# The keys' stabiliser moved into the free columns of the maxima's banks, without a diagonal matrix, and waits that others imply left out

## The diff under test

The transpose of `mxk` goes into columns 384 to 508 of bank 2, just ahead of the second `dash` of the step, and is followed there by a reduction on VectorE just ahead of the second maxima. The values are then handed out with `stab` itself, broadcast along its free axis, as the stationary matrix, and the identity as the moving one, into columns 384 to 431 of bank 1, ahead of the third `dash`; `stabd` and the operation that made it are gone. The three operations that make `off` move from the head of the second step of a group to places between other VectorE work of the first. In both stages waits that another wait implies are left out, or made only in some steps or outside the loop. The diff below leaves out further hunks of the last kind (ScalarE's waits in both stages, and single waits of TensorE and VectorE in the expert stage) and most context.

```diff
-    stabd = sb("stabd", [G * HEADS, G * HEADS])
...
+    MB, NB = HALF, 256
 
...
         def expand_k(b, u, half):
-            if half == 0:
...
                 expand_k(t - KQ, j - KQ, 0)
-            if j == 0 and there(t - 4, BATCH):
-                if due(t - CT):
-                    with apart(pe, t - CT) as count:
-                        pe.wait_ge(d["cbd"], 1)
-                        pe.wait_ge(d["cbd"], count)
-                with apart(pe, 4 * t) as count:
-                    pe.wait_ge(d["max"], 1)
-                    pe.wait_ge(d["max"], count)
-                nc.tensor.transpose(B_C[0:G * HEADS, MB:MB + S], mxk[:, :, :].rearrange("p b h -> p (b h)"),
-                                    ident[0:S, 0:S]).then_inc(p["mxT"], 1)
             if there(t, BATCH):
...
-                    pe.wait_ge(a["z"], b)
-                if due(t - PJ):
-                    pe.wait_ge(a["rnT"], t - PJ if there(t - PJ - 1, BATCH) else BATCH)
+                if (j - Z) % G == 0:
+                    pe.wait_ge(g["off"], b + G)
                 for n, lo in enumerate((0, KB)):
...
-                if due(b):
-                    pe.wait_ge(d["rn"], b)
...
+            if j == 0 and there(t - 4, BATCH):
+                with apart(pe, 4 * t) as count:
+                    pe.wait_ge(d["max"], 1)
+                    pe.wait_ge(d["max"], count)
+                nc.tensor.transpose(B_M[1][0:G * HEADS, MB:MB + S], mxk[:, :, :].rearrange("p b h -> p (b h)"),
+                                    ident[0:S, 0:S]).then_inc(p["mxT"], 1)
             if there(t, BATCH):
                 dash(t, 1)
...
-                    pe.wait_ge(d["stab"], 2 * i - 1)
-                if j == 1 and there(t - 5, BATCH):
-                    pe.wait_ge(d["off"], 3 * i)
                 pe.wait_ge(g["kl"], b + 1)
-                if due(b):
+                if due(b) and (isinstance(b, int) or (j - CT) % 4 in (1, 2)):
                     pe.wait_ge(d["cbd"], b)
                 y = yk_all[:, bass.ds(b, 1), :, :].rearrange("p b r n -> p b (r n)")
...
             if there(b, BATCH):
-                pe.wait_ge(d["rn"], b + 1)
+                if isinstance(b, int):
+                    pe.wait_ge(d["rn"], b + 1)
                 pe.wait_ge(a["z"], t - Z + 1 if there(t - Z, BATCH) else BATCH)
-                if due(b):
-                    pe.wait_ge(a["rnT"], b)
                 for n in range(2):
                     last = nc.tensor.transpose(B_T[0:HH * NY, (2 + n) * S:(3 + n) * S],
                                                rn[(j - PJ) % 2][:, n * HH * NY:(n + 1) * HH * NY], ident[0:S, 0:S])
                 last.then_inc(p["rnT"], 1)
+            if j == 0 and there(t - 4, BATCH):
+                pe.wait_ge(d["stab"], i)
+                nc.tensor.matmul(B_M[0][0:S, MB:MB + G * HEADS], stab[:, :].broadcast_to([G * HEADS, S]),
+                                 ident[0:G * HEADS, 0:G * HEADS], start=True, stop=True).then_inc(p["stab"], 1)
             if there(t, BATCH):
                 dash(t, 2)
             if there(t - KQ, BATCH):
                 expand_q(t - KQ, j - KQ, 1)
             b = t - NU
             if there(b, BATCH):
-                pe.wait_ge(d["cbd"], b + 1)
-                pe.wait_ge(a["eq"], 2 * b + 2)
+                if isinstance(b, int):
+                    pe.wait_ge(d["cbd"], b + 1)
                 if due(b):
                     pe.wait_ge(d["rn"], b)
                 for n in range(HH):
...
                 pe.wait_ge(a["sq"], t + 1 if there(t, BATCH) else BATCH)
-                if due(b):
+                if due(b) and isinstance(b, int):
                     pe.wait_ge(d["h"], b)
                 for n in range(2):
                     last = nc.tensor.matmul(B_RAW[0:S, 0:DIM], rnT[(j - PJ) % 2][:, n, :], w_vo[:, n, :],
                                             start=(n == 0), stop=(n == 1))
                 last.then_inc(p["proj"], 1)
-            if j == 0 and there(t - 4, BATCH):
-                if there(t - CT, BATCH):
-                    pe.wait_ge(d["cbd"], t - CT + 1)
-                pe.wait_ge(d["stab"], 2 * i)
-                nc.tensor.matmul(B_C[0:S, MB:MB + G * HEADS], ones[0:G * HEADS, 0:S], stabd[:, :], start=True, stop=True)\
-                    .then_inc(p["stab"], 1)
-
         return step
 
...
         def maxima(t, j, i, c):
-            if c == 2 and j == 0:
-                if due(i):
...
                                  B_M[c % 2][0:S, 0:HALF].rearrange("p (h m) -> p h m", m=M), AX).then_inc(d["max"], 1)
 
         def step(t, j, i):
-            if j == 0 and there(t - 4, BATCH):
-                if due(i):
-                    dve.wait_ge(p["mxT"], i)
-                nc.vector.reduce_max(stab[:, :], B_C[0:G * HEADS, MB:MB + S], AX).then_inc(d["stab"], 1)
-                if due(2 * i - 1):
-                    dve.wait_ge(d["stab"], 2 * i - 1)
-                nc.vector.tensor_scalar(stabd[:, :], ident[0:G * HEADS, 0:G * HEADS], stab[:, 0:1], None, ALU.mult)\
-                    .then_inc(d["stab"], 1)
-            if j == 1 and there(t - 5, BATCH):
-                grp = bass.ds(t - 5, G)
-                if due(t - 5):
-                    dve.wait_ge(g["off"], t - 5)
-                nc.vector.tensor_scalar(off0[:, :, :], dg_all[:, grp, :], -0.5, LN_1E4, ALU.mult, ALU.add)\
-                    .then_inc(d["off"], 1)
-                if due(3 * i - 2):
-                    dve.wait_ge(d["off"], 3 * i - 2)
-                nc.vector.tensor_tensor(off[:, :, 0, :], off0[:, :, 0:HEADS], mx_all[:, grp, 0:HEADS], ALU.subtract)\
...
                 nc.vector.reciprocal(rden[u][:, :].rearrange("p (n w) -> p n w", w=2), num[:, :, :, NY]).then_inc(d["rden"], 1)
+            if j == 0 and there(t - 4, BATCH):
+                if there(t, BATCH):
+                    dve.wait_ge(p["dash"], 4 * t + 2)
+                else:
+                    dve.wait_ge(p["mxT"], i)
+                nc.vector.reduce_max(stab[:, :], B_M[1][0:G * HEADS, MB:MB + S], AX).then_inc(d["stab"], 1)
             if there(t, BATCH):
                 maxima(t, j, i, 1)
+            if j == 0 and there(t - 4, BATCH):
+                dve.wait_ge(d["dg"], t)
+                nc.vector.tensor_scalar(off0[:, :, :], dg_all[:, bass.ds(t - 4, G), :], -0.5, LN_1E4, ALU.mult, ALU.add)\
+                    .then_inc(d["off"], 1)
             b = t - BK
             if there(b, BATCH):
                 u = (j - BK) % 2
                 num = B_R[0:S, NB:NB + HH * RP].rearrange("p (n x) -> p n x", x=RP)[:, :, 0:2 * R1]\
                     .rearrange("p n (w r) -> p n w r", w=2)
                 dve.wait_ge(d["rden"], b + 1)
-                if due(b - 1):
-                    dve.wait_ge(p["rnT"], b - 1)
                 nc.vector.tensor_tensor(rn[u][:, :].rearrange("p (n w r) -> p n w r", n=HH, w=2), num[:, :, :, 0:NY],
                                         rden[u][:, :].rearrange("p (n w r) -> p n w r", w=2, r=1).broadcast_to([S, HH, 2, NY]),
                                         ALU.mult).then_inc(d["rn"], 1)
+            if j == 0 and there(t - 4, BATCH):
+                if due(3 * i - 2):
+                    dve.wait_ge(d["off"], 3 * i - 2)
+                nc.vector.tensor_tensor(off[:, :, 0, :], off0[:, :, 0:HEADS], mx_all[:, bass.ds(t - 4, G), 0:HEADS], ALU.subtract)\
+                    .then_inc(d["off"], 1)
             b = t - CT
             if there(b, BATCH):
                 dve.wait_ge(p["ctx"], b + 1)
-                if due(b - 1):
-                    dve.wait_ge(p["num"], b - 1)
                 for w in range(2):
                     rows = slice(64 * w, 64 * w + 64)
                     last = nc.vector.reduce_sum(cbd[(j - CT) % 2][rows, :, w * R1:(w + 1) * R1],
                                                 B_C[rows, 0:HH * 3 * R1].rearrange("p (n w r) -> p n r w", n=HH, w=3), AX)
                 last.then_inc(d["cbd"], 1)
+            if j == 0 and there(t - 4, BATCH):
+                if there(t, BATCH):
+                    dve.wait_ge(p["dash"], 4 * t + 3)
+                else:
+                    dve.wait_ge(p["stab"], i)
+                nc.vector.tensor_tensor(off[:, :, 1, :], off0[:, :, HEADS:2 * HEADS],
+                                        B_M[0][0:S, MB:MB + G * HEADS].rearrange("p (b h) -> p b h", b=G), ALU.subtract)\
+                    .then_inc(d["off"], 1)
             if there(t, BATCH):
                 maxima(t, j, i, 2)
                 maxima(t, j, i, 3)
...
                     pe.wait_ge(att_d["off"], 3 * NG)
-                pe.wait_ge(a["tile"], 3 * groups(i, j, SC) + 3)
-                pe.wait_ge(d["conv"], 3 * groups(i, j, SC) + 3)
+                if s == 0:
+                    pe.wait_ge(a["tile"], 3 * groups(i, j, SC) + 3)
+                    pe.wait_ge(d["conv"], 3 * groups(i, j, SC) + 3)
...
-                    pe.wait_ge(a["probT"], b)
                 for e in range(NE):
...
                 dve.wait_ge(d["rden"], m + 1)
```

(59 more changed lines are left out.)

## The program it belongs to

```python
def _L0_attn_ref(x, Wq, Wk, Wv, Wo, proj):
    def softmax_kernel(data, proj, is_query):
        data_normalizer = data.shape[-1] ** (-0.25)
        ratio = proj.shape[0] ** (-0.5)
        data_dash = jnp.einsum('bhsd,md->bhsm', data_normalizer * data, proj)
        diag = 0.5 * data_normalizer ** 2 * jnp.sum(data * data, axis=-1, keepdims=True)
        if is_query:
            stab = jnp.max(data_dash, axis=-1, keepdims=True)
        else:
            stab = jnp.max(data_dash, axis=(-2, -1), keepdims=True)
        return ratio * (jnp.exp(data_dash - diag - stab) + EPS)
    ...
    qp = softmax_kernel(q, proj, is_query=True)
    kp = softmax_kernel(k, proj, is_query=False)
    k_sum = jnp.sum(kp, axis=2)
    d_inv = 1.0 / jnp.einsum('bhsm,bhm->bhs', qp, k_sum)
    ctx = jnp.einsum('bhsm,bhsd->bhmd', kp, v)
    out = jnp.einsum('bhsm,bhmd,bhs->bhsd', qp, ctx, d_inv)
    return out.transpose(0, 2, 1, 3).reshape(B, S, DIM) @ Wo
...
h = _L0_tok_ref(x, ...)                        # (64, 20000) audio -> (64, 125, 192) tokens
h = h + _L0_attn_ref(_layernorm(h), ...)       # 12 heads of 16, 64 random features
h = h + _L0_ffn_ref(_layernorm(h), ...)        # 3 experts: causal attention over 125 tokens, gated mix
```

## Where the time went without the edit

| | before |
|---|---|
| device time, median of 3 | 694.77 us (693.33 to 694.78) |
| the profiled execution's own time | 694.79 us |
| its span in the trace | 693.0 us |
| PE busy | 635.3 us (92%) |
| PEld busy | 498.8 us (72%) |
| DVE busy | 563.9 us (81%) |
| ACT busy | 493.8 us (71%) |
| POOL busy | 302.3 us (44%) |
| chain that ended last, by engine | PE 48%, DVE 18%, issue 10%, ACT 8% |

### Its profile

How to read it: one execution, slowest core, us unless ns; L and a number is a source line. 1 busy time by engine, 2 the same in 40 slices (tenths; PEclk the granted TensorE clock), 3 DMA queues, 4 the chain that set the end, 5 groups by cost and what they waited for, 6 DMA issues and landing times.

```text
span 693.0 us, 20302 instructions
## 1 busy us (share of the span) xinstructions
PE 635.3 (92%) x5460; PEld 498.8 (72%) x5460; DVE 563.9 (81%) x1809; ACT 493.8 (71%) x1633; POOL 302.3 (44%) x513
## 2 busy tenths in 40 slices
PE   5899289999999999999988689999999999999996
PEld 2554136777777777777866568888888888888874
DVE  1689788999999999999967658878888888888653
ACT  3899117877777777777866447777777777777774
POOL 2234505666666666666675123333333333333220
PEclk9999656999999999999999989999999999999999
DMA  5420000000000000000000000000000000000001
GB/s 124 108 70 5 0 1 1 2 3 0 0 0 0 0 0 0 0 0 0 3 2 1 1 0 19 24 19 21 22 22 22 22 22 22 20 20 22 25 28 34
DMA packets 19829, 11.90 MB, mean 17 GB/s; under 512 B 10222, under 2 KB 19496, under 8 KB 19788
## 3 DMA queue, kind: packets, MB, share of 16 engines
q1 hardware_dynamic: 18848, 11.23, 6.0%
q10 hardware_dynamic: 940, 0.17, 0.2%
HBM read 5.15 MB, written 6.14 MB: 16 GB/s over the span
## 4 chain that ended last, share of the span: by engine, by line
PE 48%; DVE 18%; issue 10%; ACT 8%; POOL 1%; DVEq 1%; POOLq 0%; ACTq 0%
PE bank L725 7%; PE bank L843 7%; PE bank L831 4%; PE bank L1225 3%; PE bank L740 3%; PE bank L733 3%; ACT f_prob L1292 3%; PE bank L796 2%; DVE mxk L928 2%; PE bank L778 2%; PE bank L1176 2%; PE bank L816 2%; PE bank L1237 2%; PE bank L1202 2%; DVE f_q0c L1405 2%
## 5 line engine op out<-in xcount | busy, mean ns | idle before, releaser
L1045 POOL TENSOR_TENSOR kl<-kf,kh 125x768 f16<-125x768 f32 x64 | 105.1, 1642 | 9.4 <-POOL kh L1039 0.2
L1469 POOL TENSOR_TENSOR f_rstd<-f_vare,neg_half 125x1 f32<-125x1 f32 x64 | 35.4, 554 | 138.6 <-DVE f_vare L1379 138.6
L1292 ACT ACTIVATE f_prob<-bank,f_nmax 125x125 f32<-125x125 f32 x192 | 67.4, 361 | 18.5 <-DVE f_nmax L1373 18.5
L870 ACT ACTIVATE qf<-bank 128x375 f32<-128x375 f32 x128 | 62.2, 486 | 24.7 <-PE bank L740 24.4
L863 ACT ACTIVATE kf<-bank 125x384 f32<-125x384 f32 x128 | 63.0, 493 | 20.5 <-PE bank L733 19.6
L1039 POOL CAST kh<-kf 125x768 f16<-125x768 f32 x64 | 52.8, 824 | 55.7 <-PE bank L796 46.8
L928 DVE TENSOR_REDUCE mx_all<-bank 125x384 f32 (+1 forms) x128 | 69.3, 547 | 1.0 <-PE bank L725 0.4
L928 DVE TENSOR_REDUCE mxk<-bank 125x6 f32<-125x384 f32 x128 | 65.6, 553 | 4.2 <-PE bank L725 2.4
L843 PE MATMUL bank<-w_vo,rnT 84*125 84x192 f32 x256 | 58.0, 350 | 1.1 <-ACT rnT L912 1.1
L984 DVE TENSOR_REDUCE cbd<-bank 64x90 f32<-64x270 f32 x128 | 55.2, 432 | 1.1 <-PE bank L796 0.2
L1255 ACT ACTIVATE f_zTh<-bank 128x250 fp32r<-128x250 f32 x64 | 24.4, 381 | 41.9 <-PE bank L1160 41.9
(11 more groups left out here) (220 smaller groups left out, 2105.6 us busy)
## 6 DMA issues: line engine op xcount, KB each, us to landing
out<-h_all SPq DMA_DIRECT2D x64, 93.8 KB
xg<-in_x SPq DMA_DIRECT2D x16, 195.3 KB
f_w<-in_f_w SPq DMA_DIRECT2D x1, 304.0 KB
f_w<-in_f_w SPq DMA_DIRECT2D x2, 152.0 KB
wqk_a<-in_wq SPq DMA_DIRECT2D x1, 144.0 KB
wqk_a<-in_wk SPq DMA_DIRECT2D x1, 144.0 KB
wv_a<-in_wv SPq DMA_DIRECT2D x1, 144.0 KB
projb<-in_projb SPq DMA_DIRECT2D x1, 144.0 KB
```

The costliest lines, as they stand in the source:

```text
L870: nc.scalar.activation(qf[u % 4][:, 3 * half:3 * half + 3, 0:S], B_X[half][:, 0:3 * S].rearrange("p (n s) -> p n s", n=3), ACT.Exp).then_i ...
L1045: nc.gpsimd.tensor_tensor(kl[(j - KQ) % 2][:, :], kf[(j - KQ) % 2][:, :], kh[(j - KQ) % 2][:, :], ALU.subtract).then_inc(g["kl"], 1)
L1292: last = nc.scalar.activation(prob[u][:, e, :], B_S[0:S, e * S:(e + 1) * S], ACT.Exp, bias=nmax[u][:, e:e + 1], accum_out=den[u][:, e:e + 1])
```

## Measured

| | before | after |
|---|---|---|
| device time, median of 4 | 694.77 us (693.33 to 695.86) | 701.21 us (700.89 to 701.70) |
| span of the profiled execution | 693.0 us | 699.3 us |
| DVE busy | 563.9 us | 574.8 us |
| PE busy | 635.3 us | 626.4 us |

What follows compares the result with a forecast made beforehand. TensorE was taken to bound the attention stage, with VectorE close behind and binding in each group's first step after the change. 694.8 - 10.4 (stabiliser) - 1 (expert-stage waits) = 683.4 us, range 677.5 to 689.5 us.

Steps and rivals of the forecast that it cites:

- TensorE sets the pace in the attention stage and VectorE is close behind: Attention stage: the chain of waits runs through TensorE's matmuls almost without a gap; a plain step takes 3.95 us.
- handing out the keys' maxima costs 1.40 us a group of four steps: Attention stage, first two steps of each group: the stabiliser costs 1.28 + 0.12 us extra, 22.4 us over 16 groups.
- 0.75 us remain: Attention stage, group's first step: VectorE binds after the change, leaving 0.75 us; saving 0.65 us a group, 10.4 us in all.
- three of 0.20 us that make the offsets: Attention stage, VectorE: three offset operations of about 0.20 us each stay, with the 0.28 us reduction 0.88 us in all.
- the waits left out are worth 1 us in the expert stage: Expert stage, TensorE busy 203.20 of 210.00 us: omitted waits can shorten at most 6.8 us; 1 us estimated.
- the reduction between two maxima might delay TensorE: Attention stage: TensorE stalls 0.4 us in two steps a group, 1.55 us a group, 696.2 us; chance of slower 0.03.

## Looking back

### Why the prediction was wrong

The forecast was 683.4 us, 11.4 us less than before; the kernel took 701.2 us, 6.4 us more.

**The main cause.** The change moved a small VectorE subtraction with both operands in SBUF (the queries' offsets less their maxima, 48 values a partition) from a place where GpSimd was idle to one where GpSimd is running its largest operation, a subtraction of 768 values a partition. There it is held until GpSimd is done: 1.62 us instead of 0.21 us, in 13 of 16 groups. VectorE comes late with the maxima that follow, and TensorE waits 1.40 us for them. With this one operation moved behind GpSimd's, and nothing else changed, the kernel took 678.3 us instead of 701.2 us; with its first operand in PSUM and its place kept it took 682.8 us; with GpSimd's operation cut to half its columns it was held 0.90 us and the kernel took 688.2 us. The kernel before took 694.8 us beside the change and 695.4 us beside the other three.

The Trainium skill, "SBUF — State Buffer", section "Who interferes with whom", says that a DVE instruction with two SBUF inputs contends with a GpSimd instruction that reads SBUF. The traces here agree for GpSimd's large subtraction, 1.62 us beside its 1.64 us and 0.21 us without; beside a GpSimd operation of one value a partition, which reads SBUF as well, no hold was seen, 0.21 us. The section also says that issue order decides who blocks. That fits the one subtraction here that began 0.04 us ahead of GpSimd's and took 0.21 us, though GpSimd's, 1.66 us then, was hardly longer.

**That TensorE sets the pace in the attention stage and VectorE is close behind.** Right for the kernel before. There VectorE was busy 308 of the 350 us from 80 to 430 us, and in that stage's plain steps its operations followed one another almost without a gap. So time added on VectorE in the first step had little room to hide, and beside the 1.41 us that the held subtraction added TensorE got a pause of 1.40 us.

**That handing out the keys' maxima costs 1.40 us a group of four steps, of which 0.75 us remain.** This is the step that failed. The 0.75 us came from VectorE's operations, among them three of 0.20 us that make the offsets. The trace of before gave that figure at a place where GpSimd was waiting for them, and the forecast carried it to a place beside GpSimd's cast and subtraction. Against four plain steps of 3.82 us, 15.28 us, the change's group of 17.57 us leaves 2.29 us and not 0.75 us. The held subtraction is 1.41 us of that, and the operation that makes its first operand (`off0`), which ends with GpSimd's cast at 0.53 us instead of 0.20 us, another 0.33 us. With the subtraction moved behind GpSimd's the group took 16.11 us, and 0.83 us remain. That this is near 0.75 us is in part luck: it still holds the 0.33 us of `off0`, and without them some 0.5 us would remain, an estimate from these figures, as the operations overlap their neighbours. GpSimd had no place in the forecast at all, though it was busy 198 of those 350 us, and `off0` had been held once in the kernel before, 0.45 us instead of 0.20 us. The hold of `off0` was seen only and not tested by itself.

**That the waits left out are worth 1 us in the expert stage, and nothing in the attention stage.** The expert stage gave 1.3 us (271.6 to 270.3 us). The attention stage was missed, a term put at nothing without a reason: a plain step, 3.92 to 3.95 us before, fell to 3.82 us. With the waits put back and the maxima handed out in the new way all the same, the kernel took 710.8 us, so leaving them out gives 9.6 us (1.4%, which the ratios 1.0234 and 1.0095 to the kernel before give as well). A plain step of TensorE took 3.93 us again in that kernel, and a group took 18.3 us instead of 17.6 us; on VectorE the difference lies in the group's first step, 6.8 us instead of 6.1 us. This gain hid a part of the loss: the new hand-out alone costs 2.3%, and the whole change 0.95%.

**That the reduction between two maxima might delay TensorE, and the time end near 696 us.** This was the forecast's way to a slower kernel. The direction was this one, the mechanism another. The reduction took 0.21 us, less than the 0.28 us before, and with the one subtraction moved the kernel was 2.3% faster than before with the reduction in that very place.

**The clock.** The forecast had no term for TensorE's clock. After the 1.40 us pause of TensorE the granted clock fell in three groups to between 0.50 and 0.66 for about 4 us, near its lower level (1.2 GHz), and each of those groups took some 1.4 us more, about 4 us in all. The groups between these had the same pause and kept their clock; why is open. With the subtraction moved there was no such pause and no such group, and the granted clock from 145 to 340 us was 1.00 instead of 0.97.

### What to carry to other kernels

Before a VectorE operation is moved, look at what GpSimd runs at the new place: a duration measured beside an idle GpSimd does not go with it when both operands are in SBUF. Such a hold is not shown as idle time but inside the operation's own record, and it is found by comparing ends: a tiny operation that is long and ends within 0.1 us of GpSimd's. One operand in PSUM, or a place behind GpSimd's operation, took it away here.

### What the runs showed of the hardware beyond that

A VectorE operation with one SBUF input can be held too: `off0`, a multiply and add from SBUF to SBUF of 96 values a partition, took 0.53 us when it ran into GpSimd's cast and ended 0.07 us behind it; in the last group, ahead of the cast, it took 0.19 us. The same kind of operation with 48 values and its output in PSUM was not held: 0.19 to 0.20 us in all 16 groups, in 13 of them started 0.08 or 0.09 us behind GpSimd's subtraction. Whether the place of the output or the size made the difference is not shown. Reductions of SBUF data (384 values a partition, 0.54 us) took the same time beside GpSimd's subtraction as without it.
